# Octonion feed-forward kernel: the conditioned projection in 64-row array tiles, and one bank for the sums shared by gate and up

## The edit

From the second tile on, each y matmul becomes two: the even batch in array rows 0 to 63 and the odd one in rows 64 to 127. Each has 64 rows of x as the stationary operand (still 128 columns) and a 64x64 condition matrix as the moving one. Even batches go to bank 7, odd ones to bank 5. ScalarE copies and squares each bank apart. To free bank 5 the shared sums use bank 2 for all chunks but chunk 1, so that the shared matmuls of a chunk wait for VectorE's read of the chunk just before. In the first tile one y round moves from after chunk 1 to chunk 2. The first tile's own y is made as before.

```diff
-    Y_AT_FIRST = {(1, 1): 0, (2, 1): 1, (3, 0): 2, (3, 1): 3}
+    Y_AT_FIRST = {(2, 0): 0, (2, 1): 1, (3, 0): 2, (3, 1): 3}
...
-        def bank_pr(s):
-            return ps[:, 3 * s + 2, :].rearrange("p (m t) -> p m t", m=2)
+        def bank_pr(c):
+
+            return ps[:, 5 if c == 1 else 2, :].rearrange("p (m t) -> p m t", m=2)
...
+        def bank_y_of(b):
+            return ps[:, (Y_BANK, 5)[b], 0:TOK].rearrange("p (i s t) -> p i s t", i=2, s=SUB)
+
+        def of_batch(ap, b):
+
+            return ap.rearrange("p i (s b t) -> p i s b t", s=SUB, b=2)[:, :, :, b]
...
 (ScalarE)
-                if T > 0:
-                    act.wait_ge(y_ready, NY * T)
-                act.activation(y_f[:, 2 * r:2 * r + 2, :], bank_y(T, r), ACT.Copy).then_inc(y_copied, 1)
-                if T > 0:
-                    act.wait_ge(norm_done, T)
-                act.activation(y_sq[:, 2 * r:2 * r + 2, :], bank_y(T, r), ACT.Square).then_inc(y_squared, 1)
+                parts = slice(2 * r, 2 * r + 2)
...
+                act.wait_ge(y_ready, NY * T)
+                act.activation(of_batch(y_f[:, parts], 0), bank_y_of(0), ACT.Copy)
+                act.activation(of_batch(y_f[:, parts], 1), bank_y_of(1), ACT.Copy).then_inc(y_copied, 1)
+                act.wait_ge(norm_done, T)
+                act.activation(of_batch(y_sq[:, parts], 0), bank_y_of(0), ACT.Square)
+                act.activation(of_batch(y_sq[:, parts], 1), bank_y_of(1), ACT.Square).then_inc(y_squared, 1)
...
 (TensorE, y_round)
+                            pe.wait_ge(wd_ready, SUB * (T - 1))
...
+                if T > 0:
+                    if r == 0:
+                        pe.wait_ge(p_ready, NC * (T - 1) + 2)
+                    for i in range(2):
+                        f = P * (2 * r + i)
+                        for s in range(SUB):
+                            for b in range(2):
+                                rows = slice(C * b, C * b + C)
+                                mm = pe.matmul(bank_y_of(b)[:, i, s], x_in[rows, s, f:f + P], cond_bd[rows, s, rows],
+                                               start=True, stop=True)
+                    mm.then_inc(y_done, 1)
+                    return
...
 (TensorE, third_chunk)
-                pe.wait_ge(p_ready, n - 1)
+                pe.wait_ge(p_ready, n if c == C3 else n - 1)
+                if c == C3 + 1 and T + 1 < NT:
+
+                    pe.wait_ge(y_squared, 4 * (T + 1) + 4)
...
 (TensorE, shared)
-                if n >= 2:
-                    pe.wait_ge(p_ready, n - 1)
-                if T > 0 and c < 2:
+                if c > 1:
+                    pe.wait_ge(p_ready, n if c > 2 else n - 1)
+                elif T > 0:
                     pe.wait_ge(wd_ready, SUB * (T - 1) + c + 1)
                 for m in range(2):
-                    mm = group(bank_pr(s)[:, m], m, [(slots[wpr[K, b][0]], q, 8 + wpr[K, b][1]) for b in range(2)])
+                    mm = group(bank_pr(c)[:, m], m, [(slots[wpr[K, b][0]], q, 8 + wpr[K, b][1]) for b in range(2)])
```

More of the change, by code:

```diff
@@ L646, in copy_y @@
                 act.wait_ge(y_done, 4 * T + r + 1)
-                if T > 0:
-                    act.wait_ge(y_ready, NY * T)
-                act.activation(y_f[:, 2 * r:2 * r + 2, :], bank_y(T, r), ACT.Copy).then_inc(y_copied, 1)
-                if T > 0:
-                    act.wait_ge(norm_done, T)
-                act.activation(y_sq[:, 2 * r:2 * r + 2, :], bank_y(T, r), ACT.Square).then_inc(y_squared, 1)
+                parts = slice(2 * r, 2 * r + 2)
+                if T == 0:
+                    act.activation(y_f[:, parts, :], bank_y(T, r), ACT.Copy).then_inc(y_copied, 1)
+                    act.activation(y_sq[:, parts, :], bank_y(T, r), ACT.Square).then_inc(y_squared, 1)
+                    return
[5 more added lines that the diff above has]
+                act.activation(of_batch(y_sq[:, parts], 1), bank_y_of(1), ACT.Square).then_inc(y_squared, 1)
             def y_hi(T):
@@ L979, in chunk @@
                     dve.wait_ge(z_ready_dve, T)
-                signed_add(p_sb, bank_pr(s), q_sb[:], G2[K // 2] if K % 2 else 1).then_inc(p_ready, 1)
+                signed_add(p_sb, bank_pr(c), q_sb[:], G2[K // 2] if K % 2 else 1).then_inc(p_ready, 1)
                 if c > 0:
```

## What the kernel has to compute

```python
def reference(x, itok, cond_weights, w_gate, w_up, w_down):      # x is 32 x 64 x 1024
    y = jnp.einsum('bct,bcd->bdt', x, cond_weights[itok])        # one 64 x 64 matrix per batch
    # ternary_dequant: scale = mean|W|, W -> scale * clip(round(W / scale), -1, 1)
    # oct_ternary_linear: M = einsum('jik,jod->koid', S_OCT, Wq);  einsum('...id,koid->...ko', xp, M)
    yp = y.reshape(32, 64, 8, 128)
    gate = oct_ternary_linear(yp, w_gate).reshape(32, 64, -1)    # 8 components of 341 hidden channels
    up = oct_ternary_linear(yp, w_up).reshape(32, 64, -1)
    h = silu(gate) * up
    return x + oct_ternary_linear(h.reshape(32, 64, 8, -1), w_down).reshape(x.shape)
```

## The kernel as it stood

| | before |
|---|---|
| median of three runs | 698.95 us |
| the profiled execution, its span | 700.02 us, 698.2 us |
| TensorE matmuls busy | 658.9 us, 94% |
| VectorE, ScalarE, GpSimd busy | 528.3, 325.7, 360.8 us |
| y matmuls (L1141), 256 records, busy | 35.7 us |
| mean granted TensorE clock | 0.985 |

### Profiler output for the unedited kernel

The page is one execution under the profiler, slowest core; times in us unless marked ns, Lnnn a source line. Parts: engine busy times, 40 slices in busy tenths (PEclk is TensorE's granted clock), DMA queues, the critical chain, the costliest instruction groups (busy, mean ns, idle before and its releaser), DMA issues.

```text
span 698.2 us, 17481 instructions
## 1 busy us (share of the span) xinstructions
PE 658.9 (94%) x7174; PEld 605.8 (87%) x7174; DVE 528.3 (76%) x897; ACT 325.7 (47%) x562; POOL 360.8 (52%) x411
## 2 busy tenths in 40 slices
PE   3579989999999999999999999999999999999988
PEld 3468978899999998999999999999999999988986
DVE  1898956867877697777878688776878678787884
ACT  4545665254443536254553545345452544435440
POOL 1200468347646566358555466367653476465553
PEclk9799999999999999999999999999999999999996
DMA  8200003032002200032001310022000300021001
GB/s 334 65 2 1 1 2 127 1 123 65 2 1 87 100 2 2 2 121 65 2 2 36 95 58 2 1 92 96 2 1 4 120 2 1 3 91 32 1 2 61
DMA packets 10578, 31.54 MB, mean 45 GB/s; under 512 B 3330, under 2 KB 3330, under 8 KB 10370
## 3 DMA queue, kind: packets, MB, share of 16 engines
q1 hardware_dynamic: 9906, 28.81, 11.7%
q10 hardware_dynamic: 592, 1.61, 0.7%
HBM read 22.02 MB, written 8.39 MB: 44 GB/s over the span
## 4 chain that ended last, share of the span: by engine, by line
PE 72%; DVE 13%; ACT 7%; issue 4%; POOL 2%; DMA 1%; ACTq 1%; DVEq 0%
PE ps L1154 40%; PE ps L1309 23%; PE ps L1141 4%; PE ps L1162 3%; DVE pu_sb L801 2%; DVE pu_sb L932 2%; ACT z_op L697 2%; DVE pu_sb L965 1%; DVE z_op L910 1%; PE ps L1214 1%; POOL h_pairs L592 1%; ACT h_op L678 1%; DVE odd_gu_sb L801 1%; ACT h_f L683 1%; DMA cond_bd<-in_L_cond_weights_dram 1%
## 5 line engine op out<-in xcount | busy, mean ns | idle before, releaser
L592 POOL TENSOR_TENSOR h_pairs<-h_f 128x256 f32<-128x256 f32 (+2 forms) x128 | 135.4, 1085 | 189.1 <-ACT h_f L683 131.3
L1154 PE MATMUL ps<-y_op,gate_table 128*128 128x256 f16 x1408 | 181.5, 274 | 7.0 <-DVE y_op L894 4.2
L1154 PE MATMUL ps<-y_op,up_table 128*128 128x256 f16 x1408 | 180.9, 274 | 0.2 <-DVE up_table L846 0.2
L1154 PEld LDWEIGHTS ps<-y_op,gate_table 128*128 128x128 f16 x1408 | 137.7, 98 | 24.4 <-DVE y_op L894 4.3
L1154 PEld LDWEIGHTS ps<-y_op,up_table 128*128 128x128 f16 x1408 | 138.2, 98 | 17.1 <-DVE up_table L846 0.7
L503 POOL TENSOR_TENSOR o_sb<-o_sb,wd_sb 128x256 f32<-128x256 f32 (+1 forms) x150 | 87.3, 617 | 91.4 <-DVE wd_sb L1026 90.2
L592 POOL TENSOR_TENSOR z_f<-h_pairs 128x512 f32<-128x512 f32 (+1 forms) x80 | 103.1, 1310 | 33.4 <-DVE z_op L910 31.1
L1162 PE MATMUL ps<-third_table,y_op 128*128 128x170 f16 x1408 | 108.3, 236 | 0.0
L1162 PEld LDWEIGHTS ps<-third_table,y_op 128*128 128x128 f16 x1408 | 104.7, 97 | 0.3
L1309 PE MATMUL ps<-down_u,z_op 128*128 128x256 f16 (+1 forms) x768 | 93.5, 279 | 3.0 <-DVE z_op L910 3.0
L801 DVE TENSOR_TENSOR pu_sb<-ps,q_sb 128x170 f32<-128x170 f32 (+1 forms) x128 | 65.0, 508 | 40.8 <-ACT q_sb L714 16.2
(11 more groups left out here) (98 smaller groups left out, 640.2 us busy)
## 6 DMA issues: line engine op xcount, KB each, us to landing
x_in<-in_x_dram SPq DMA_DIRECT2D x8, 1024.0 KB, 5.2
o_sb<-in_x_dram SPq DMA_DIRECT2D x16, 512.0 KB, 3.5
out_dram<-o_sb SPq DMA_DIRECT2D x15, 512.0 KB, 2.7
h_op<-in_L_ffn_w_gate_dram ACTq DMA_DIRECT2D x3, 512.0 KB, 6.5
h_op<-in_L_ffn_w_up_dram SPq DMA_DIRECT2D x3, 512.0 KB, 7.3
z_op<-in_L_ffn_w_down_dram SPq DMA_DIRECT2D x1, 1536.0 KB, 11.3
out_dram<-o_sb SPq DMA_DIRECT2D x2, 256.0 KB, 2.7
cond_bd<-in_L_cond_weights_dram SPq DMA_DIRECT2D x30, 16.0 KB, 2.9
```

The source lines that it names most:

```text
L592: return pool.tensor_tensor(dst, a, b, ALU.add if sign > 0 else ALU.subtract)
L1154: mm = pe.matmul(dst, table[m][:, slot, q, :], y_op[:, op, e, :], start=(i == 0 and e == 0), stop=(i == len(terms) - 1 and e == 1))
```

## A guess before measuring

The prediction took TensorE as the bound, with weight loads pacing the y rounds. Side-by-side half loads leave rounds near 0.89 us, so 699 us plus a 3 us allowance gave 702 us, range 688 to 724.

## On the chip

Slower: a run takes 1.1% more time than it did.

The changed kernel took 705.78 us (median of four runs, 704.27 to 707.52), against 698.27 us for the kernel before in its four runs beside it. The ratio is 1.0113, with a 95% interval of 1.0087 to 1.0139: slower by about 7.5 us. The forecast was 702 us.

The account below looks back on a forecast made before the run.

Parts of the forecast that it names:

- TensorE is the bound, and a round is paid in full: Where the change acts, TensorE's matmuls bound the kernel; y rounds between gate and up matmuls have no idle time, 0.89 us each.
- loads pace the round, and the two row halves load side by side: In y rounds, loads at 0.111 us each set the pace; with both halves loading together, a round stays near 0.89 us.
- The likeliest case: Over 28 y rounds: half loads run side by side, plus 3 us allowance, 699 + 3 = 702 us, tail toward 724.
- the 1.1 ns a column: Float32 weight loads: 202 ns for 128 columns against 154 ns for 85, taken to show that loads alone pace a round.
- the price of changing between full-array and half-array matmuls: Changes between the two matmul kinds on TensorE: no separate figure, covered with the first tile by 1 to 3 us.
- an allowance of 1 to 3 us: Added time for the first tile, where VectorE is behind, and for changes between full-array and half-array matmuls: 1 to 3 us.
- the bank and the waits cost nothing: Shared matmuls on one bank wait for VectorE's read, ending 305.24 us; next group starts 307.81 us, so 2.6 us are spare.
- ScalarE's copies: ScalarE gets twice the copies of y, claimed to be off the path; no time was put on them.

## Looking back

### Why the forecast had the direction right and the size wrong

**The cause.** The kernel became 7.5 us slower mainly because the 64-row matmuls make nothing faster here and TensorE loses time on the way into them and on the way out. A y round, which stands between gate and up matmuls with no idle time, went from 0.90 to 1.25 us, of which 0.10 us comes back in the loads right behind it; 24 such rounds give 24 x 0.25 = 6.0 us. When two rounds were made in one visit, so that the same small matmuls needed 12 visits instead of 24, the kernel was 3.0 us slower than the kernel before (ratio 1.0043, interval 1.0028 to 1.0057), which is 12 x 0.25 us. A second part, 1.8 us in the profiled execution, is a longer wait of TensorE for VectorE in six tiles.

**What was right: TensorE is the bound, and a round is paid in full.** No wait swallowed the time that the 24 rounds lost.

**What was right: loads pace the round, and the two row halves load side by side.** The likeliest case said that halving the streamed columns brings nothing, since a float32 load of 128 columns already takes 0.111 us, and that two half loads together take what a full one took. With all 128 rows and 64 streamed columns a load still came every 0.112 us, and the kernel took 719.97 us. The half loads came two every 0.111 us when the halves alternated, and one every 0.11 us while all were of the same half; with eight matmul records of one half and then eight of the other the kernel took 719.33 us. One reading behind this was off: the 1.1 ns a column came from a mean of 202 ns that holds loads of the first tile of up to 333 ns. With the 192 ns of the other loads it is (192 - 154) / 43 = 0.88 ns a column, 0.113 us for 128 columns, which is the pace; 1.1 ns would have given 0.14 us. The Trainium skill, "TensorE: Matmul & The Clock Gate", section "LDWEIGHTS (loading the stationary operand)", says that a load's time follows its columns and not its rows, 107 ns for 128 columns as an estimate by its formula; the pace in the trace agrees, with 0.11 us from load to load for 64 and for 128 rows, though the record of one such load lasts 0.19 us.

**What was wrong: the price of changing between full-array and half-array matmuls.** The forecast put it, together with the first tile, into an allowance of 1 to 3 us, and added 3 us to the 699 us of the kernel before. It measured 0.25 us a visit, 6.0 us in all. Before, the first load of a group started 0.27 us ahead of the end of the last matmul of the group before; at a boundary of the two kinds it starts only 0.07 to 0.08 us ahead. That is 0.20 us lost twice, less 0.05 us on the way out and less 0.10 us in the loads behind it. That each of 24 rounds crosses this boundary twice should have been multiplied out. The matmul records of the kernel before last 0.275 us, of which only 0.111 us show as pace; if an emptied array lays the rest bare, 0.16 us, twice in 24 rounds, that is an estimate of 7.9 us, too much by 1.9 us but far nearer than the allowance. The Trainium skill, "TensorEngine Tiling (Array Packing)", section "Key Properties", states that changing the tiling mode drains TensorE; the trace agrees, with the 0.2 us on either side.

**What was left out: the wait for VectorE.** The forecast put nothing on the way in which longer rounds shift VectorE against GpSimd. In six tiles VectorE's subtraction for z started earlier within the GpSimd operation that was under way and took 1.71 us instead of 1.44 us (in one of the six, 1.22 us), and TensorE waited 0.26 us longer behind it, 0.47 us in that one: 1.8 us. When two rounds shared a visit the subtraction took 1.44 us again and the wait was as before. Each kernel has one profiled execution, so whether the other runs of the changed kernel have this wait is not shown.

**What was right: the bank and the waits cost nothing.** The forecast had 2.6 us to spare between VectorE's read of the shared sums and the next chunk's shared matmuls. With the single bank, the longer waits and the moved round, but y made by full-array matmuls, the kernel took 697.59 us, ratio 0.9994 (0.9981 to 1.0007). ScalarE's copies, 0.38 us each for half a bank where it was 0.60 us for a whole one, stayed off the path: the kernel whose y matmuls use all 128 rows and stream 64 columns has them too, and its rounds alone (24 x 0.84 = 20.2 us, from 0.90 to 1.74 us) account for its 21 us within 1.5 us.

**What stayed out: the first tile.** The forecast's allowance of 1 to 3 us was for it too. It grew by 0.4 us, nearly all of it a DMA wait of 11.2 us instead of 10.8 us, although its four rounds took longer too; TensorE waits for other engines there often enough to take that in.

What is left open is why the subtraction for z meets the GpSimd operation earlier in the changed kernel alone: it does not in the kernels with longer rounds still (1.74 us each), so it is a matter of how the engines fall in step, which no run here isolates. That emptying the array is what takes the time at a boundary is an inference: the runs show that it goes with each visit and with the half-array matmuls alone.

### What to carry to other kernels

Cutting a matmul into row halves pays by what paces it: if weight loads of 128 columns do, two halves side by side are no faster than one full load, however little they stream. Count how often the instruction stream changes between full-array and half-array matmuls, and charge each visit (0.25 us net here: 0.20 us in, 0.15 us out, 0.10 us back behind it); short rounds scattered among full-array matmuls are the worst place for them. If such matmuls are wanted all the same, gather them into few long visits and alternate the halves.

### What the hardware showed that was not expected

- Entering half-array matmuls costs 0.20 us, a gap of 0.21 us named "issue" in the profile, and leaving them 0.15 us, of which 0.10 us comes back because the first two full-array loads start 0.015 us apart. That holds in every one of 24 rounds. Changing between float16 and float32 or between banks costs nothing: 0.01 us ahead of a full-array float32 round.
- Two loads of 64 rows in different halves run side by side (a pair every 0.111 us), and two in the same half do not (one every 0.11 us).
- Side-by-side loading does not need strict alternation: in a round with one half after the other, nine loads were under way in a stretch of 0.44 us in the middle, where four were at its start.
- VectorE's subtraction for z ends 1.08 us after the GpSimd operation that is under way when it starts, in all six kernels, and so takes from 1.22 to 1.71 us in those tiles.
